# Gathering a block's two expert rows nine slots behind its sorting, and storing its sum ahead of the tiles

## The diff under test

The distance `BEHIND` goes from 11 to 9. GpSimd issues the row gathers of block i - 9 in iteration i, behind the second group's gathers as before (the `min` gives the same place, as every iteration has four groups). VectorE sums block i - 9 in the same iteration i, behind the first add; before, it summed block i - 12 behind the second add. The SyncE queue stores block i - 9 in iteration i ahead of the iteration's tiles; before, it stored block i - 12 behind them. After the loop the sums begin at block 90, before at block 87. In TensorE's program `group(1, n)` gets a wrapper, `step2`, with the same order of work.

```diff
--- before.py
+++ after.py
@@ -83,7 +83,7 @@
 CAP = 4096
 RE = CAP + P
 FILL, FILLS = 4, NEXP * RE // P // 4
-BEHIND, KEEP = 11, 16
+BEHIND, KEEP = 9, 16
 VISITS = [[(0, 1, 2), (3, 4, 5), (6, 7)][k % 3] for k in range(NI - 3)] + [(0, 1, 2, 3), (4, 5, 6, 7), tuple(range(NEXP))]
 TILES2 = [e for v in VISITS for e in v]
 TAT = [sum(len(v) for v in VISITS[:k]) for k in range(NI + 1)]
@@ -660,12 +660,12 @@
         for i in range(1, NI + 2):
             if i < NI:
                 load_x(i + 1)
+            if i > BEHIND:
+                store_sum(i - BEHIND)
             if i > 1:
                 for n in range(TAT[i - 2], TAT[i - 1]):
                     store_tile(n, i - 1)
-            if i > BEHIND + 1:
-                store_sum(i - BEHIND - 1)
-        for c in range(NI + 1 - BEHIND, NI + 1):
+        for c in range(NI + 2 - BEHIND, NI + 1):
             store_sum(c)
         for u in range(2):
             sp.wait_ge(m_out[u], NI // 2 * 16)
@@ -755,7 +755,7 @@
         for i in range(NI):
             for n in range(CUM2[i], CUM2[i + 1]):
                 gather(NG1 + n, NG - 1 - n)
-                if n == CUM2[i] + 1 and i > BEHIND:
+                if n == min(CUM2[i] + 1, CUM2[i + 1] - 1) and i > BEHIND:
                     rows_of(i - BEHIND)
         for c in range(NI - BEHIND, NI + 1):
             rows_of(c)
@@ -2025,6 +2028,8 @@
                         selection(q + R)
 
             turn2(0)
+            if i > BEHIND:
+                sum2(i - BEHIND)
             if s:
                 linear2(s)
                 moments2(s)
@@ -2032,8 +2037,6 @@
                     newton2(n)
                 norm2(s)
             turn2(1)
-            if i > BEHIND + 1:
-                sum2(i - BEHIND - 1)
             if s:
                 front2(s)
             turn2(2)
@@ -2044,7 +2047,7 @@
                 weights2(s)
                 places2(s)
                 counts2(s)
-        for c in range(NI - BEHIND, NI + 1):
+        for c in range(NI + 1 - BEHIND, NI + 1):
             sum2(c)
         v.tensor_reduce(bad[:, 0:1], most[:, 0, :], axis=AX.X, op=ALU.max)
         then(v.tensor_reduce(bad[:, 1:2], most[:, 1, :], axis=AX.X, op=ALU.max))
```

More of the change, by code:

```diff
@@ L1363, in project2, with step2 @@
             t.then_inc(m_y, 1)
+        def step2(n):
+            group(1, n)
         pe.wait_ge(s_const, 5)
@@ L1370, in _ @@
             tiles = range(TAT[last - 1], TAT[last]) if last > 0 else []
-            if groups:
-                group(1, groups[0])
+            for n in groups[0:1]:
+                step2(n)
             if last > 0:
@@ L1376, in _ @@
                 lin2(s)
-            if groups:
-                group(1, groups[1])
+            for n in groups[1:2]:
+                step2(n)
             for j, n in enumerate(tiles[0:2]):
                 hidden2(n, j, last)
-            if groups:
-                group(1, groups[2])
+            for n in groups[2:3]:
+                step2(n)
             if s:
@@ L1391, in _ @@
             for n in groups[3:]:
-                group(1, n)
+                step2(n)
             for j, n in enumerate(tiles[2:]):
```

## What the kernel has to compute

```python
x = x + gcn2(layernorm(x), edges, weights)     # two layers: agg(norm * (x @ W)[src]) + b, relu
t = layernorm(x)
probs = softmax(t @ router_w.T)
rw, re = top_k(probs, 2); rw = rw / rw.sum()
moe = t
for e in range(8):
    moe = moe + combine[:, e] * (gelu(t @ w1[e] + b1[e]) @ w2[e] + b2[e])
out = x + moe
```

## The kernel as it stood

| | before |
|---|---|
| time, median of 2 runs | 4553.94 us |
| profiled execution, its own time | 4532.48 us |
| its span | 4530.7 us |
| TensorE matmul busy | 3653.3 us (81%) |
| GpSimd busy | 2976.5 us (66%) |
| VectorE busy | 2483.3 us (55%) |
| mean granted TensorE clock | 0.834 |
| gathers of messages (L724) | 2868, 955 ns each |
| gathers of a block's rows (L752) | 196, 961 ns each |

### Its profile

The page is one execution under the profiler, slowest core; times in us unless marked ns, Lnnn a source line. Parts: engine busy times, 40 slices in busy tenths (PEclk is TensorE's granted clock), DMA queues, the critical chain, the costliest instruction groups (busy, mean ns, idle before and its releaser), DMA issues.

```text
span 4530.7 us, 70283 instructions
## 1 busy us (share of the span) xinstructions
PE 3653.3 (81%) x21363; PEld 3144.7 (69%) x21364; DVE 2483.3 (55%) x9841; ACT 837.1 (18%) x2926; POOL 2976.5 (66%) x3128
## 2 busy tenths in 40 slices
PE   7778788877878887778888878888888888888884
PEld 6467677766776776667767767777767777767773
DVE  6768568646557543246655554554555555555542
ACT  4301001000000000012222222222222222222221
POOL 3177767767677777767766666666666666666652
PEclk9889999989899997779877887777778777687776
DMA  6445555555564555334434443334344334343431
GB/s 144 116 135 152 176 154 150 167 158 171 158 178 121 162 165 151 111 105 128 126 115 115 121 119 110 113 115 116 114 116 121 110 115 119 111 120 116 115 107 62
DMA packets 355172, 586.62 MB, mean 129 GB/s; under 512 B 69474, under 2 KB 255573, under 8 KB 354792
## 3 DMA queue, kind: packets, MB, share of 16 engines
q0 software_dynamic: 147072, 401.80, 31.8%
q1 hardware_dynamic: 200542, 175.22, 12.3%
q10 hardware_dynamic: 7178, 5.02, 0.5%
HBM read 473.15 MB, written 108.62 MB: 128 GB/s over the span
## 4 chain that ended last, share of the span: by engine, by line
PE 37%; POOL 25%; DMA 15%; issue 13%; DVE 7%; ACT 2%; SPq 1%; DVEq 1%; POOLq 0%; ACTq 0%
POOL msg L724 21%; PE part L1209 12%; PE psY L1362 7%; DMA msg<-ytab,srcT 6%; PE psY L1360 4%; DMA old<-ytab 4%; DMA out<-new 4%; PE psY L1276 3%; POOL new L752 3%; PE psY L1268 2%; PE psD L1209 2%; PE psD L1351 2%; PE psG L1159 2%; DVE wbuf L1869 1%; DVE sel L1662 1%
## 5 line engine op out<-in xcount | busy, mean ns | idle before, releaser
L724 POOL DMA_INDIRECT msg<-ytab,srcT x2868 | 2738.2, 955 | 1052.6 <-issue 847.4
L1209 PE MATMUL part<-sel,msg 128*128 128x96 f32 x8880 | 1367.9, 319 | 436.5 <-DMA msg<-ytab,srcT 435.7
L1209 PEld LDWEIGHTS part<-sel,msg 128*128 128x128 f32 x8880 | 1311.8, 233 | 474.3 <-DMA msg<-ytab,srcT 434.8
L1662 DVE TENSOR_SCALAR sel<-iota,relT,ewT 128x96 f32<-128x96 f32 x2868 | 769.0, 342 | 2.0 <-ACT accbuf L835 1.2
L1671 DVE TENSOR_TENSOR accbuf<-accbuf,part 128x192 f32 x555 | 195.6, 352 | 975.9 <-PE part L1209 925.4
L752 POOL DMA_INDIRECT new<-ytile,gidx x196 | 188.4, 961 | 410.9 <-DMA out<-new 358.1
L1362 PE MATMUL psY<-wbuf,new 128*128 128x256 f32 x1080 | 396.9, 502 | 0.0
L1268 PE MATMUL psY<-wbuf 128*128 128x196 f32 x1072 | 290.5, 375 | 116.2 <-DVE wbuf L1869 78.5
L1209 PE MATMUL psD<-sel,msg 128*128 128x96 f32 x2592 | 333.7, 285 | 32.9 <-DMA msg<-ytab,srcT 32.8
L1209 PEld LDWEIGHTS psD<-sel,msg 128*128 128x128 f32 x2592 | 326.4, 203 | 39.2 <-DMA msg<-ytab,srcT 37.4
L1362 PEld LDWEIGHTS psY<-wbuf,new 128*128 128x128 f32 x1080 | 231.1, 237 | 147.2 <-issue 120.7
(11 more groups left out here) (282 smaller groups left out, 3683.3 us busy)
## 6 DMA issues: line engine op xcount, KB each, us to landing
msg<-ytab,srcT POOLq DMA_INDIRECT x2868
old<-ytab SPq DMA_DIRECT2D x294, 128.0 KB, 3.3
ytile<-new SPq DMA_DIRECT2D x270, 128.0 KB
ytile<-gb SPq DMA_DIRECT2D x66, 512.0 KB
ytab<-xS SPq DMA_DIRECT2D x99, 128.0 KB
ytab<-msg SPq DMA_DIRECT2D x98, 128.0 KB, 1.8
accbuf<-in_x SPq DMA_DIRECT2D x97, 128.0 KB, 3.0
xS<-in_x SPq DMA_DIRECT2D x97, 128.0 KB
```

The costliest lines, as they stand in the source:

```text
L724: pool.indirect_dma_start(msg[:, r * GT + j, :], None, ytab[q >= NG1], bass.IndirectOffsetOnAxis(ap=srcT[:, g * GT + j:g * GT + j + 1].bit ...
L1209: m = pe.matmul(slot[:, h * W:(h + 1) * W], msg[:, tile0 + j, h * P:(h + 1) * P], sel[:, sel0 + j, :], start=(j == 0), stop=(j == GT - 1))
L1662: t = v.tensor_scalar(sel[:, r * GT + j, :], iota[:, 0:W], relT[:, g * GT + j:g * GT + j + 1], ewT[:, g * GT + j:g * GT + j + 1], ALU.is_e ...
```

## Expected

GpSimd was taken to set the pace: an iteration falls from 25.8 to 22.9 us, about 249 us over 86 iterations; less 15 us for returning waits, 4554 - 234 = 4320 us, range 4265 to 4420.

## Measured

New time over old: 0.9325, so faster.

The changed kernel takes 4250.02 us (median of 2 runs, 4247.26 to 4252.79) against 4553.94 us. The ratio is 0.9325 with a 95% interval of 0.9283 to 0.9367. The kernel before scatters more than the changed one: 13 more runs of it on one chip, beside the first four experiments, gave 4520.51 to 4574.89 us with a median of 4541.91 us. The two profiled executions span 4530.7 and 4251.0 us, 279.7 us apart.

A forecast was written before the change was run, and what follows sets the result against it.

The forecast's parts named there:

- this wait: Second layer, GpSimd before the row gathers, for the output store two blocks earlier: 3.7 us each, 294.0 us, should vanish.
- The step that failed: the sum: Second layer: 86 iterations x 2.9 us, about 249 us, less 15 us, a gain of 234 us.
- the iteration: Second layer after the change: 22.9 us per iteration expected, a little above GpSimd's own 22.6 us.
- waits that would come back: A margin of 15 us taken off the forecast gain for waits that return after the change.
- the end: After the last tile: two blocks fewer about balance two iterations gaining a pair of row gathers early (5 us).
- The sum's 25.8 us for an iteration before: Second layer before the change: 1360 message gathers between 2200 and 4400 us, 85 iterations of about 25.8 us.
- the halved clock behind the wait: TensorE in the second layer: after waiting for messages its granted clock falls from 1.00 to 0.50.
- The feared other side: VectorE waits perhaps 5 us after each first add; if TensorE loses its clock, time near 4580 us; slower 0.03.
- the next bound: TensorE in the second layer: not the next bound, busy 21.5 us an iteration at clock 0.78, about 18.5 at 0.91.

The follow-up runs named there:

- the first four experiments: Kernel before with one change each: four pairs of row buffers, 4254.03 us; distance 9, 4554.12; store ahead of tiles, 4254.94; sum in its gather's iteration, 4256.23.

## Review

### Why the direction was right and the size was not

**The cause.** The kernel before lost its time in a wait of GpSimd, 237.3 us or 3.4 us an iteration between 2300 and 4100 us, for the output store that frees a pair of row buffers. That store was issued behind an iteration's tiles, the tiles waited for TensorE, and TensorE waited for messages that GpSimd gathers behind the rows. The change took the wait away, and GpSimd's iteration fell from 25.81 to 22.64 us, its own time without a wait. With four pairs of buffers in place of two, and the order of sums and stores left as it was, the kernel took 4254.0 us: the late release of the buffers is the cause. The prediction named this wait as what the change removes, and that held.

**Which part of the change does it.** The prediction took the sum two iterations back and the store ahead of the tiles together. Each is enough: with the store ahead of the tiles alone the kernel took 4254.9 us, with the earlier sum alone 4256.2 us. The distance of nine in place of eleven by itself leaves the wait where it was (256.3 us between 2300 and 4100 us) and the time too: 4554.1 us, ratio 1.0006 with an interval of 0.9976 to 1.0036.

**The step that failed: the sum.** It forecast a gain of 234 us, and 304 were measured. The difference of 70 us has four parts.
- About 24 us are scatter between executions. The durations came from a profiled execution of 4532.5 us, the forecast started from the two runs' median of 4553.9 us, and 13 more runs had a median of 4541.9 us. The two traces differ by 279.7 us, not 304.
- About 22 us are the iteration: 22.9 us were put down where GpSimd's own 22.6 had been read. It came to 22.64 us, and 86 iterations of 0.26 us are 22 us.
- 15 us were taken off for waits that would come back. Between 2200 and 4100 us nothing stood before the row gathers but 50.3 us of issue and 0.9 us of waiting for VectorE.
- Some 8 us are the end, which was put at nothing: two blocks fewer behind the last tile were to balance row gathers that begin two iterations earlier (5 us). Four blocks fewer stand there, 8 sums in place of 12, and from the first of these stores to the end of the span it is 31.9 us in place of 46.8. Against these 14.9 us stand the 5 us and another 2.4: the stores behind the last tile began 76.7 us after the last message gather, before 74.2. Two of the four blocks come from the distance, as with it alone 10 sums stood there (39.6 us); one comes from the store's place and one from the earlier sum, as with either alone 11 stood there.

The sum's 25.8 us for an iteration before stand for 2200 us over 85 iterations, which is 25.9; between 2300 and 4100 us it measured 25.81, so nothing of the difference comes from there.

**TensorE's clock.** The prediction read the halved clock behind the wait and treated it as a consequence. It was also a part of the loop: in one turn of 24.07 us, 10.5 us were TensorE at 0.50, and the next store stood behind that work. With eight matmuls that nobody reads in the place where TensorE waited, the clock rose from 0.78 to 0.94 and the kernel before fell from 4517.6 to 4387.6 us, with the same order of stores. With sixteen of them it rose to 0.98, but they took 6.91 us of TensorE's time an iteration, and the kernel came to 4464.8 us only. What the clock alone is worth stays open, as every filler takes time too. In the changed kernel eight raised the clock from 0.84 to 0.96, and the iteration stayed at 22.64 us. The Trainium skill (page "TensorE: Matmul & The Clock Gate", section "HAM oscillation — how this bites in real kernels") tells of a kernel whose waits for DMA bring the clock down again and again, so that each burst of matmuls starts cold. The trace before agrees, with 0.50 behind a wait of 5.8 us; in the changed kernel the clock drops too, but the iterations lose no time by it. Behind the last message gather, where TensorE's work leads to the last tile, a lower clock goes with a later end: the stores behind the last tile began 76.7 us after that gather at a clock of 0.71 over the first 60 us, and with the eight matmuls in the kernel 66.6 us at 0.89.

**The feared other side.** The prediction's strongest way to a slower kernel was VectorE standing some 5 us after each first add for a gather that GpSimd starts late. It stood 41.2 us in 27 times over 1900 us, half a microsecond an iteration and 3.1 us at most, and GpSimd waited for VectorE's sorting 0.9 us in all between 2200 and 4100 us. That TensorE was not the next bound held as well, though not at the clock that was put down for it: 18.5 us an iteration were expected at 0.91, and it was busy 623.62 / 700 of an iteration, 20.2 us, at 0.84. At the upper clock its work is 16.5 us. With a filler of 3.5 us an iteration the pace stayed, with one of 6.91 us TensorE was the limit.

### What to carry to other kernels

When an engine that runs its program in order waits for a buffer, look at what releases the buffer and what stands ahead of that release in its own queue. Here a store behind two or three tiles in a queue cost 3.2 us in each of some 86 iterations, and a move of three lines, an earlier sum or two more pairs of buffers each took it away. If the wait is all that holds the pace-setting engine back, put down that engine's own time as the forecast, and set margins against it only where a row shows the next wait. Take the starting time and the durations from the same execution, or carry the scatter between them into the range. And count what stands behind the last tile from the program: here four blocks left it, not two.

### What the runs showed that was not expected

Adding work made the slow kernel faster: eight filler matmuls, 3.5 us an iteration, took it from 4517.6 to 4387.6 us, with TensorE's clock at 0.94 in place of 0.78. That the clock is the way by which they helped is inferred: all else that they give TensorE is more work.

Three different cures and the whole change ended within 6.2 us of each other, 4250.0 to 4256.2 us. They share one floor, GpSimd's 18 gathers an iteration at about 1.26 us each, which is 22.6 us.

GpSimd's program runs in order here: message gathers stood behind a row gather that waited, up to 10.1 us at a time in the kernel before, and once their turn came almost nothing but issue stood before them (405.5 of 414.3 us between 2200 and 4400 us). The Trainium skill says of the engine's queue "GPSIMD is per-Q7 strict FIFO" (page "TensorE: Matmul & The Clock Gate", section "Architectural detail: the array is 16× 32×32, not 1× 128×128"); the trace agrees, with 3.36 us of wait before a row gather at 3308.43 us and the next message gather only at 3310.94 us.

A float32 matmul of 128x256 shows as two records and took 0.43 us at the upper clock (16 filler matmuls in 6.91 us, 32 records). The filler of 16 had been put at 4.2 us and was too long.
